# Hybrid transformer block on 8 cores: another way to keep ties and to turn two sparse tiles at the end of the second attention round

## What was changed

Four things change together. (1) GpSimd marks each bit-searched tile's ties twice, once in place with +APART+1 and once shifted right by one element with -APART, instead of once with 1 and scaling an identity. VectorE's scan adds the two with add, add, starting at SHIFT - APART, so that it gives SHIFT plus the running number at a tie, and 1024 less than that elsewhere (below 0); one pass then compares it and multiplies the weights above and at the value in place, and gives their sum as well. The separate sum on GpSimd goes. (2) The turn of tiles 2 and 3 is now that of 0 and 1, four transposes each, and tile 3's turn moves behind the sparse products of tiles 0 and 1; the dense projection of half 1 goes ahead of the sparse product of tile 3. (3) The unused products: in the round's last six steps 2, 4, 4, 3, 2, 1 in place of 0, 0, 3, 3, 3, 3, held only by the last maximum but one and written to another bank; ahead of L1's first turn 4 in place of 8. (4) L1's feed-forward: `out_of` of half 0 is cut in two with half 1's turn between; the bias add of both halves moves from VectorE to GpSimd.

```diff
+END_WARM = (2, 4, 4, 3, 2, 1)
-WARM = {..., "end": 3, ..., "sparse": 8, "L1": 24}
+WARM = {..., "sparse": 4, "L1": 24}
...
# order of the pieces, second round
-                ("sparse_turn", 0), ("sparse_turn", 1), ("context_turn", ("B", 0)), ("tied_turn", 2)])
+                ("sparse_turn", 0), ("sparse_turn", 1), ("context_turn", ("B", 0)), ("sparse_turn", 2)])
             out.setdefault(max(TURN_AT), []).extend([
-                ("tied_turn", 3), ("project_out", ("B", 0)), ("sparse_out", 0), ("sparse_out", 1),
-                ("context_turn", ("B", 1)), ("sparse_out", 2), ("sparse_out", 3), ("project_out", ("B", 1)),
+                ("project_out", ("B", 0)), ("sparse_out", 0), ("sparse_out", 1), ("sparse_turn", 3),
+                ("context_turn", ("B", 1)), ("sparse_out", 2), ("project_out", ("B", 1)), ("sparse_out", 3),
...
             piece("turn", ("L1", 0))
+            piece("add_bias", 0)
             piece("into", ("L1", 0, range(FT)))
...
-            piece("out_of", ("L1", 0))
-            piece("add_bias", 0)
             piece("normalise", ("L1", 1))
+            piece("out_of", ("L1", 0, range(FT // 2)))
             piece("turn", ("L1", 1))
+            piece("add_bias", 1)
+            piece("out_of", ("L1", 0, range(FT // 2, FT)))
             piece("into", ("L1", 1, range(FT)))
-            piece("out_of", ("L1", 1))
-            piece("add_bias", 1)
+            piece("out_of", ("L1", 1, range(FT)))
...
# GpSimd
-                pool.tensor_scalar(tied[b][:, :], E[:, BIT_TILES[b], :], least[:, b:b + 1], None, ALU.is_equal
-                                   ).then_inc(sem("tied_ready"), 1)
-                pool.tensor_scalar(ident_least[b][:, :], ident[:, :], least[:, b:b + 1], None, ALU.mult
-                                   ).then_inc(sem("ident_least"), 1)
-            def sum_kept(b):
...
+                pool.tensor_scalar(tied[b][:, 0:SEQ], E[:, BIT_TILES[b], :], least[:, b:b + 1], APART + 1.0,
+                                   ALU.is_equal, ALU.mult).then_inc(sem("tied_ready"), 1)
+                pool.tensor_scalar(left_tie[b][:, 1:SEQ + 1], E[:, BIT_TILES[b], :], least[:, b:b + 1], -APART,
+                                   ALU.is_equal, ALU.mult).then_inc(sem("left_tie"), 1)
...
# TensorE
-                elif r and PAIRS + 1 < step <= ROUND_END:
-                    pe.wait_ge(sem("max_done"), 2 * PAIRS)
-                    keep_warm(wide[3], WARM["end"])
+                elif r and step <= ROUND_END:
+                    pe.wait_ge(sem("max_done"), 2 * PAIRS - 1)
+                    keep_warm(wide[0], END_WARM[step - PAIRS])
...
-                elif name == "tied_turn":
-                    b = k - BIT_TILES[0]
-                    pe.wait_ge(sem("ident_least"), b + 1)
-                    pe.wait_ge(sem("bits_kept"), b + 1)
-                    pe.wait_ge(sem("above_kept"), b + 1)
-                    for kt in range(T):
-                        at = slice(kt * P, (kt + 1) * P)
-                        pe.matmul(wide[k][:, at], W[:, k, at], ident[:, :], start=True, stop=False)
-                        last = pe.matmul(wide[k][:, at], order[b][:, at], ident_least[b][:, :], start=False, stop=True)
-                    last.then_inc(sem("sp_T"), 1)
...
# VectorE
                 dve.wait_ge(sem("least_ready"), b + 1)
-                dve.scalar_tensor_tensor(W[:, i, :], E[:, i, :], least[:, b:b + 1], E[:, i, :], ALU.is_gt,
-                                         ALU.mult, accum_out=over[:, b:b + 1]).then_inc(sem("above_kept"), 1)
+                dve.scalar_tensor_tensor(W[:, i, :], E[:, i, :], least[:, b:b + 1], E[:, i, :], ALU.is_ge,
+                                         ALU.mult).then_inc(sem("with_ties"), 1)
...
                 dve.wait_ge(sem("tied_ready"), b + 1)
-                tie_steps.did(dve.tensor_tensor_scan(order[b][:, :], tied[b][:, :], tied[b][:, :], float(SHIFT),
-                                                     ALU.add, ALU.max))
+                dve.wait_ge(sem("left_tie"), b + 1)
+                tie_steps.did(dve.tensor_tensor_scan(order[b][:, :], tied[b][:, :], left_tie[b][:, :],
+                                                     SHIFT - APART, ALU.add, ALU.add))
...
-                dve.scalar_tensor_tensor(order[b][:, :], order[b][:, :], ties_left[:, col], tied[b][:, :],
-                                         ALU.is_le, ALU.mult).then_inc(sem("bits_kept"), 1)
+                dve.scalar_tensor_tensor(W[:, i, :], order[b][:, 0:SEQ], ties_left[:, col], W[:, i, :], ALU.is_le,
+                                         ALU.mult, accum_out=ssel[:, i:i + 1]).then_inc(sem("bits_kept"), 1)
```

More of the change, by code:

```diff
@@ L78 @@
 SHIFT = SEQ - 2 * KEEP
+APART = 2.0 * SEQ
 FIRST_TOP, LAST_TOP = 4, 37
@@ L83 @@
 VALUES_IN, BIAS_IN = 5, 12
+END_WARM = (2, 4, 4, 3, 2, 1)
 RAMP_WARM = (0, 1, 1, 1, 1, 1)
-WARM = {"start": 14, "first": 4, "step": 2, "end": 3, "context": 2, "norm": 10, "F1": 4, "sparse_qk": 2, "sparse": 8, "L1": 24}
+WARM = {"start": 14, "first": 4, "step": 2, "context": 2, "norm": 10, "F1": 4, "sparse_qk": 2, "sparse": 4, "L1": 24}
 ROWS_IN = ("bv_A", "bv_B", "bo_A", "bo_B", "bvp", "b2", "ff2b", "g1", "be1", "g2", "be2")
@@ L204, in build @@
         sided = sb("sided", [P, 2])
-        rest_kept = sb("rest_kept", [P, 2])
-        ident_least = [sb(f"ident_least{b}", [P, P]) for b in BITS]
-        over = sb("over", [P, 2])
         ties_left = sb("ties_left", [P, 2])
-        tied = [sb(f"tied{b}", [P, SEQ]) for b in BITS]
-        order = [sb(f"order{b}", [P, SEQ]) for b in BITS]
+        tied = [sb(f"tied{b}", [P, SEQ + 1]) for b in BITS]
+        left_tie = [sb(f"left_tie{b}", [P, SEQ + 1]) for b in BITS]
+        order = [sb(f"order{b}", [P, SEQ + 1]) for b in BITS]
         top8 = sb("top8", [P, T, 8])
@@ L362, in run @@
                     piece("into", ("F1", 1, range(FT // 2)))
-                    piece("out_of", ("F1", 0))
+                    piece("out_of", ("F1", 0, range(FT)))
                     piece("into", ("F1", 1, range(FT // 2, FT)))
-                    piece("out_of", ("F1", 1))
+                    piece("out_of", ("F1", 1, range(FT)))
                     for h in range(2):
@@ L396, in run @@
             piece("into", ("F2", 0, range(FT)))
-            piece("out_of", ("F2", 0))
+            piece("out_of", ("F2", 0, range(FT)))
             piece("update", ("F2", 0))
@@ L430, in _ @@
                 pool.memset(mpad[g][:, :, :], 0.0).then_inc(sem("mpad_zero"), 1)
+            for b in BITS:
+                pool.memset(tied[b][:, SEQ:SEQ + 1], APART).then_inc(sem("tie_edges"), 1)
+                pool.memset(left_tie[b][:, 0:1], 0.0).then_inc(sem("tie_edges"), 1)
             pool.memset(cand[:, :], START).then_inc(sem("cand_ready"), 2)
@@ L522, in piece @@
                     mark_ties(k)
-                elif name == "keep_bits":
-                    sum_kept(k)
+                elif name == "add_bias":
+                    these = slice(k * TH, (k + 1) * TH)
+                    pool.wait_ge(sem("xn_L1"), TH * (k + 1))
+                    pool.tensor_tensor(y1[:, these, :], x1n[:, these, :], bc(rows["ff2b"], TH), ALU.add
+                                       ).then_inc(sem("y1_rest"), 1)
                 elif name == "turn" and k in (("F1", 1), ("F2", 1)):
@@ L678, in piece @@
                     k, h = k
+                    if k == "L1" and h == 0:
+                        take("misc")
+                        keep_warm(misc, WARM["sparse"])
                     turn_half(h, x1n if k == "L1" else xn[k], f"T_{k}", f"xnT_{k}", ready=f"xn_{k}")
@@ L727, in piece @@
                 elif name == "sparse_turn":
-                    pe.wait_ge(sem("top_kept"), k + 1)
+                    if k in TOP_TILES:
+                        pe.wait_ge(sem("top_kept"), k + 1)
+                    else:
+                        pe.wait_ge(sem("bits_kept"), k - BIT_TILES[0] + 1)
                     pe.wait_ge(sem("max_done"), 2 * PAIRS)
@@ L762, in piece @@
                         keep_warm(wide[0], WARM["norm"])
-                    elif h:
-                        take("misc")
-                        keep_warm(misc, WARM["sparse"])
                 elif name == "route":
@@ L789, in piece @@
                 elif name == "out_of":
-                    k, h = k
+                    k, h, slices = k
                     w_out = ff2 if k == "L1" else w2
@@ L797, in piece @@
                         pe.wait_ge(sem("x_dense"), 2)
-                    for f in range(FT):
+                    for f in slices:
                         pe.wait_ge(sem(f"act_{k}"), FT * h + f + 1)
@@ L889, in piece @@
                                    accum_out=sided[:, k:k + 1]).then_inc(sem("sided_ready"), 1)
-                elif name in ("sparse_turn", "tied_turn"):
+                elif name == "sparse_turn":
                     act.wait_ge(sem("sp_T"), k + 1)
@@ L1053, in least_kept @@
                 dve.wait_ge(sem("least_ready"), b + 1)
```

(21 more changed lines are left out.)

## The program it belongs to

```python
x = x + attn_a(layernorm(x))          # 16 heads of 8, 512 tokens
x = x + ffn(layernorm(x))             # top half of the tokens by a router score
x = x + attn_b(layernorm(x))          # the second round, below
x = x + ffn(layernorm(x))

def attn_b(src):
    dense = softmax(q @ k.T / sqrt(8)) @ v           # 16 heads
    dense_output = dense @ out_proj_w.T + out_proj_b
    QK = (src @ Qp.T + ..) @ (src @ Kp.T + ..).T / sqrt(64)     # one 512x512 map
    aw = softmax(QK)
    topv, topi = top_k(aw, int(512 * 0.2))           # 102 of 512 in each row, of ties the leftmost
    sparse_attn = zeros.at[topi].set(topv)
    sparse_attn = sparse_attn / (sum(sparse_attn) + 1e-9)
    sparse_output = sparse_attn @ V
    x = layernorm1(src + sig * dense_output + (1 - sig) * sparse_output)
    ff = relu(x @ ff1_w.T + ff1_b) @ ff2_w.T + ff2_b
    return layernorm2(x + ff)
```

## The kernel as it stood

| what | value |
|---|---|
| time, median of 3 runs | 232.28 us (232.19 to 233.78) |
| the profiled execution's own time | 232.04 us |
| its span, slowest core (5) | 230.0 us; the cores 227.5 to 230.1 us |
| TensorE busy | 217.8 us (95%), of it 38.5 us in 130 unused products (L551) |
| VectorE busy | 179.4 us (78%) |
| ScalarE busy | 148.9 us (65%) |
| GpSimd busy | 73.3 us (32%) |
| granted clock of core 5, 176 to 180, 180 to 184, 184 to 188, 188 to 192 us | 0.94, 0.50, 0.71, 1.00 |
| chain that ended last | PE 73%, DVE 18%, issue 4%, ACT 2% |

### Profiler output for the unedited kernel

The page is one execution under the profiler, slowest core; times in us unless marked ns, Lnnn a source line. Parts: engine busy times, 40 slices in busy tenths (PEclk is TensorE's granted clock), DMA queues, the critical chain, the costliest instruction groups (busy, mean ns, idle before and its releaser), DMA issues.

```text
span 230.0 us, 4865 instructions; the slowest of 8 cores (227.5 to 230.1 us)
## 1 busy us (share of the span) xinstructions
PE 217.8 (95%) x1795; PEld 128.6 (56%) x1795; DVE 179.4 (78%) x387; ACT 148.9 (65%) x338; POOL 73.3 (32%) x214
## 2 busy tenths in 40 slices
PE   7999999999998789899998999999999999998995
PEld 2536566666664449543554555455454444886764
DVE  7388877777675168768999999999999884677765
ACT  2513666657567714569999999999999746404513
POOL 6200003200000040303446575465556564511330
PEclk9999999999999999999999999999999689999999
DMA  6940000000000000000000000000000000000000
GB/s 98 250 122 3 0 3 1 3 0 1 3 3 0 0 3 0 0 0 3 3 1 3 0 3 0 0 3 1 4 0 4 0 0 3 0 0 0 3 0 23
DMA packets 1654, 3.13 MB, mean 14 GB/s; under 512 B 352, under 2 KB 1248, under 8 KB 1632
## 3 DMA queue, kind: packets, MB, share of 16 engines
q1 hardware_dynamic: 1632, 2.83, 5.4%
HBM read 2.70 MB, written 0.13 MB: 12 GB/s over the span
## 4 chain that ended last, share of the span: by engine, by line
PE 73%; DVE 18%; issue 4%; ACT 2%; POOL 1%; POOLq 1%; DVEq 0%
PE low L621 18%; PE sbank L592 14%; PE pv L655 13%; PE sbank L551 10%; DVE mpad L994 5%; DVE W L1018 2%; DVE top L1020 2%; PE pv L638 2%; DVE junk L1154 2%; PE sbank L786 2%; PE low L551 2%; PE pv L641 2%; PE low L703 2%; PE sbank L747 2%; PE low L722 1%
## 5 line engine op out<-in xcount | busy, mean ns | idle before, releaser
L994 DVE TENSOR_REDUCE mpad<-sbank 128x2 f32<-128x1024 f32 x64 | 77.7, 1220 | 15.7 <-PE sbank L592 15.3
L832 ACT ACTIVATE pT<-low 128x512 f32<-128x512 f32 x122 | 66.6, 599 | 34.4 <-PE low L621 33.6
L621 PE MATMUL low<-qp,kx 32*128 32x256 f32 x488 | 78.4, 404 | 0.0
L592 PE MATMUL sbank<-kx,qm 32*128 32x512 f32 x256 | 72.1, 639 | 0.0
L621 PEld LDWEIGHTS low<-qp,kx 32*128 32x128 f32 x488 | 51.1, 186 | 14.8 <-ACT pT L832 6.0
L884 ACT ACTIVATE junk<-E,cand 128x512 bf16<-128x512 f32 x62 | 44.6, 730 | 0.3
L551 PE MATMUL sbank<-warm 128*128 128x512 bf16 x130 | 38.5, 410 | 2.2 <-POOL warm L423 1.4
L655 PE MATMUL pv<-pT,vp 128*32 128x256 f32 x512 | 34.7, 392 | 1.3 <-DVE ctxt L971 1.2
L592 PEld LDWEIGHTS sbank<-kx,qm 32*128 32x128 f32 x256 | 19.2, 182 | 14.2 <-issue 13.5
L551 PEld LDWEIGHTS sbank<-warm 128*128 128x128 bf16 x130 | 11.6, 104 | 23.0 <-issue 13.6
L655 PEld LDWEIGHTS pv<-pT,vp 128*32 128x32 f32 x512 | 13.7, 110 | 17.8 <-issue 9.9
(11 more groups left out here) (215 smaller groups left out, 280.1 us busy)
## 6 DMA issues: line engine op xcount, KB each, us to landing
w_B<-in_B SPq DMA_DIRECT2D x1, 896.0 KB, 11.2
row_pack<-in_rows SPq DMA_DIRECT2D x1, 704.0 KB, 7.5
w_A<-in_A SPq DMA_DIRECT2D x1, 576.0 KB, 9.9
x<-in_x SPq DMA_DIRECT2D x2, 128.0 KB, 2.2
w_first<-in_first SPq DMA_DIRECT2D x1, 206.0 KB, 4.4
out<-x_out SPq DMA_DIRECT2D x2, 64.0 KB, 1.6
colp<-in_colp SPq DMA_DIRECT2D x1, 0.5 KB, 11.1
own_at<-in_own_at SPq DMA_DIRECT2D x1, 1.0 KB, 10.0
```

Of the source, the lines that this page charges most:

```text
L592: last = pe.matmul(sbank[n % 2][:, c, :], qm[g][lines, tokens], kx[K_OF[g]][lines, :], start=True, stop=True)
L621: last = pe.matmul(st_bank(r, item)[:, kt % 2 * HALF:(kt % 2 + 1) * HALF], kx[K_OF[g]][lines, kt * P:(kt + 1) * P], qp[u % 2][lines, :], s ...
L832: act.activation(pT[u % 2][:, j, 2 * a:2 * a + 2, :], st_bank(r, n).rearrange("p (k q) -> p k q", q=HALF), ACT.Exp, scale=SCALE).then_inc( ...
L994: dve.tensor_reduce(lines[:, p % 2 * 2:p % 2 * 2 + 2, ONES_AT[g]], sbank[step % 2][:, :, :], AX.X, ALU.max, negate=True).then_inc(sem("max ...
```

## On the chip

New time over old: 0.9902, so faster.

| | before | after |
|---|---|---|
| time, median | 232.57 us | 230.83 us |
| the executions | 232.19 to 233.78 us | 230.18 to 230.97 us |
| ratio after to before | | 0.9902, 95% interval 0.9873 to 0.9930 |
| the profiled execution's own time | 232.04 us | 230.83 us |
| spans in it | 227.5 to 230.1 us | 227.4 to 228.8 us |

What follows compares the result with a forecast made beforehand. TensorE was taken to set the time almost alone from the second round's last maxima to the end of L1's feed-forward. Savings of 2.0 + 0.55 + 1.1 = 3.65 us gave 228.6 us from 232.28, range 227.4 to 230.7.

Steps and rivals of the forecast that it cites:

- the largest term, the shorter chain of TensorE: From the sparse tiles' turn to L1's first turn: less TensorE work saves 3.9 us, of which 2.0 us were counted.
- the term for the clock: First steps behind the loop: unused products fill TensorE's waits and prevent most of the slowest core's clock fall, 1.1 of 1.3 us.
- The double products: Turns of the two bit-searched tiles on TensorE: 2.0 us for one against 0.5 for each other tile; saving about 3.0 us.
- GpSimd's second pass: An added tie marking per bit-searched tile, 2.66 us for one pass, makes tile 3's scan 1.5 to 2 us later than possible.
- The cut of L1's output product: L1's feed-forward: cutting half 0's output product in two hides the copy behind half 1's turn, saving 0.55 us with issue gaps.
- The strongest way to the other side: Fewer unused products and new GpSimd waits let TensorE's clock fall, costing 3.5 us: 233.2 us, or 235.2 with 2 us more unhidden.

## Afterwards

### Why the prediction was right, and where it was not

The prediction was 228.6 us with a range of 227.4 to 230.7, and 0.83 for faster by over 1%. The kernel took 230.83 us against 232.57 before it, so a forecast 3.7 us became 1.7. That is 0.1 us above the range as it stands; counted from the 232.57 us that the kernel before took this time, the range reaches to 231.0 and holds it. The ratio of 0.9902 (0.9873 to 0.9930) lies just inside 1%, so "faster by over 1%" is not shown; the ratio itself says "within 1%", which had 0.13, and its interval reaches to both sides. The direction was right, but in part by luck: the largest term, the shorter chain of TensorE, brought almost nothing to a core that keeps its clock, and the term for the clock came true by another way than the one given.

**The main cause of the measured outcome.** The kernel before mostly took the time of one to three cores whose TensorE clock fell to half, from 2.4 to 1.2 GHz, for some 7 us behind the attention loop. In 13 later executions it took 231.74 to 232.60 us in the nine that had such a core (mean clock 0.985) and 230.19 to 231.05 in the four that had none. The kernel after took 230.18 to 230.97 us in six, which is the kernel before without its fall. On a core that keeps its clock the whole change is worth only 0.2 us: from the last row maximum to the end 49.8 us before and 49.6 after. TensorE's work there got 3.6 us shorter, and two more marking passes on GpSimd, with a delay of 0.56 us by the new unused products (products whose result nothing reads, run to keep TensorE active), took that back. The fall stopped counting because the marking of ties on GpSimd now sets the path and TensorE, its work cut, has room behind it, a wait of 2.16 us; GpSimd's marking itself stands behind VectorE's passes and started only 0.2 us later on the cores of the kernel before that fell (9.73 in place of 9.50 us after the last maximum). With the old unused products put back the kernel took 229.93 us in the median, and its cores at 0.985 took 227.2 us against 226.9 of those that fell nowhere. When GpSimd's second passes were also left out, the same fall cost 2.8 us again (48.6 against 45.8 us).

**Point by point.**

- *The double products and half of the unused products ahead of L1's turn leave TensorE's chain, 3.9 us.* Nearly right. With GpSimd's second passes left out and the old unused products in the six steps, L1's first turn came 23.3 us after the last maximum in place of 26.9 on a core that keeps its clock: 3.6 us. The chain had no gap by the prediction; one of 0.26 us stood in it ahead of the double products, 0.67 us on a core that kept its clock.
- *GpSimd's second pass holds tile 3 back by 1.5 to 2 us, so that 2.0 of the 3.9 remain.* This is the step that failed. Tile 3's scan started 19.96 us after the last maximum in place of 16.26, 3.7 us later. Leaving out the second passes alone brought it back to 16.8, which makes 3.1 us theirs, and the kernel from 230.83 to 228.07 us; the other 0.56 us came with the new unused products. L1's first turn started at 26.7 in place of 26.9 us, so 0.2 of the 3.9 remained, and 0.7 (26.2 us) with the old unused products put back. I had set one pass against some room. But GpSimd works them off one behind the other: tile 2's second pass (2.01 us) stands ahead of tile 3's first (2.77), tile 3's own second (2.01) behind that, and tile 2's first took 2.40 in place of 1.97 us.
- *The new unused products keep the clock and save 1.1 of 1.3 us.* Half right, with the credit in the wrong place. The fall is gone, but its harm would have gone without them. None of the 48 cores of the kernel after in six executions shows the 0.985. But the fall was worth 2.8 us to a core, not the 1.3 that the spans suggest, since the cores that fell in that execution had reached the last maximum up to 1.7 us ahead of the others. The products cost every core 0.56 us (marking starts 10.06 in place of 9.50 us after the last maximum), and without them the kernel was no slower, 229.93 us. Four of them stand ahead of a turn on TensorE that VectorE waits for right behind the loop, before its passes for the sparse tiles: it waits 1.16 us on core 4 of the kernel after and 0.59 us on the same core with the old products (rows of TensorE and VectorE of the first, then of VectorE of the second):

```profile
179.03 1.03 PE L547 MATMUL sbank<-warm 128*128 128x512 bf16 x4
...
181.54 0.21 DVE L956 RECIPROCAL rden<-pv 128x8 f32<-128x8 f32 x1 [1.16 <-PE pv L637]
```

```profile
181.59 0.21 DVE L956 RECIPROCAL rden<-pv 128x8 f32<-128x8 f32 x1 [0.59 <-PE pv L637]
```

Nor do they keep the clock whole: in the profiled executions of the four kernels that have them, 14 of 32 cores lost it later, at 188 to 196 us, and none of 24 did in three with the old ones.

- *The cut of L1's output product saves 0.55 us.* Somewhat less: from the end of L1's first turn on TensorE to the end of VectorE's last sum into L1's output it took 9.29 us before and 8.86 after (cores that kept their clock), 0.43 us, in which the bias add that moved to GpSimd is contained.
- *The strongest way to the other side: new waits for GpSimd let the clock fall again, 3.5 us.* It happened in small. Four of eight cores lost the clock at 200 to 204 us, right behind a wait of 2.16 us for tile 3, and needed 50.3 in place of 49.6 us; two others had the same wait and kept it. With eight unused products in that wait none fell there and the kernel took 230.0 and 230.2 us. So the fall cost 0.7 us in place of 3.5. TensorE was busy 1.9 to 2.6 of the 4 us before it. The Trainium skill, TensorE: Matmul & The Clock Gate, under What's actually happening, calls half clock the idle state, out of which activity releases the full clock. The traces agree as far as they go, with a granted clock of 0.63 behind the wait and 1.00 with the wait filled on core 4; the two cores that waited and stayed at 1.00 are not told apart by it.

What stays open: why, with equal code and waits, some cores fall and others don't. No run here separates that. And no trace caught the early fall in the kernel after with the old products, where its harmlessness rests on nine cores' spans. The four parts of the change were not all run singly: the shorter turns and the new order of the pieces were never taken apart.

### What to carry to other kernels

When work moves to an idle engine, add up everything which that engine has to do in order ahead of the result that is awaited, for all tiles, not the one pass that is new: here a busy share of 34% hid a stretch of 10.6 us with no wait longer than 0.1 us. Before a gain is credited to a helper such as the unused products, take it out alone: here it was a cost of 0.56 us. And on several cores measure from a common event to the end, core by core; the raw spans of one execution hid half of what a fallen clock cost, 1.3 in place of 2.8 us.

### What the runs showed of the hardware that was not expected

Two rows of the kernel before, the marking of tile 3 on core 5 and the scan of tile 2 on core 4:

```profile
190.12 1.57 POOL L479 TENSOR_SCALAR tied<-E,least 128x512 f32<-128x512 f32 x1
```

```profile
192.67 1.62 DVE L1061 TENSOR_TENSOR_SCAN order<-tied 128x512 f32<-128x512 f32 x1
```

The same GpSimd pass over 128x512 elements took 1.57 us while VectorE was idle and 2.66 us on core 4 beside VectorE's products and scan of two inputs. The scan beside it took 1.62 us, and 1.22 us with GpSimd out of its way; in the kernel after, though, the scan took 1.23 us beside a marking of 2.77. The Trainium skill, GPSIMD Engine Reference, Key points, says that GpSimd shares its SBUF interfaces with VectorE and that they contend where a VectorE instruction has two SBUF inputs. The traces agree for the pass, with 1.1 us; for the scan they are divided (0.4 us in one kernel, nothing in the other).

A core that keeps its clock repeats itself to 0.1 us or so over this stretch of 49 us, and what a fall costs goes by where it comes and what sets the path there: 2.8 us at 180 to 188 us in two kernels, 0.7 to 0.85 us at 200 to 204 us, and at 188 to 196 us nothing where GpSimd was the path, but 0.6 us in the kernel before with the new unused products (51.0 against 50.4) and 1.25 us in the kernel after without the second marking passes (47.65 against 46.4 us).
